# Experts sorted once by pair of experts, in slabs of 128 rows, with the first layer's affine part folded into its weights

**Profile.** How to read it: one execution, slowest core, us unless ns; L and a number is a source line. 1 busy time by engine, 2 the same in 40 slices (tenths; PEclk the granted TensorE clock), 3 DMA queues, 4 the chain that set the end, 5 groups by cost and what they waited for, 6 DMA issues and landing times.

```text
span 2647.8 us, 60492 instructions
## 1 busy us (share of the span) xinstructions
PE 2336.0 (88%) x19087; PEld 2249.3 (85%) x19088; DVE 2157.7 (81%) x6138; ACT 1907.2 (72%) x2436; POOL 2302.5 (87%) x1704
## 2 busy tenths in 40 slices
PE   5738999999999999999999999999407778789996
PEld 5738999999999999999999999999407777689996
DVE  5889999999999999999999999968634444456653
ACT  2678999999999999999999999533104444446553
POOL 4659999999999999999999999967865777778887
PEclk9968999999999999999999999999658998989998
DMA  9100000000000000000000000013155555559885
GB/s 259 60 0 1 0 0 0 0 0 0 0 0 0 0 0 0 0 0 0 0 0 0 0 0 0 1 50 115 41 116 173 176 173 178 167 183 225 207 211 112
DMA packets 159791, 162.16 MB, mean 61 GB/s; under 512 B 17948, under 2 KB 113741, under 8 KB 159712
## 3 DMA queue, kind: packets, MB, share of 16 engines
q1 hardware_dynamic: 126176, 126.98, 15.6%
q0 software_dynamic: 33536, 34.27, 6.4%
HBM read 45.34 MB, written 42.43 MB: 33 GB/s over the span
## 4 chain that ended last, share of the span: by engine, by line
DVE 56%; POOL 18%; issue 14%; PE 7%; DMA 2%; ACT 2%; SPq 0%; POOLq 0%; DVEq 0%; ACTq 0%
DVE pair_stats L639 25%; DVE state L682 18%; POOL sorted_rows L529 8%; DVE state L661 6%; POOL out_dram L569 4%; POOL out_dram L567 4%; PE psum L1264 2%; PE psum L1254 2%; PE psum L1104 2%; DVE it_vars L643 2%; DMA out_dram<-adjT,tokens_out 1%; DVE x_stats L639 1%; POOL row_rstd L481 1%; ACT state L972 1%; PE psum L1094 1%
## 5 line engine op out<-in xcount | busy, mean ns | idle before, releaser
L1104 PEld LDWEIGHTS psum<-w_ffn,turned 128*128 128x128 f32 x7680 | 1009.4, 192 | 36.0
L1104 PE MATMUL psum<-w_ffn,turned 128*128 128x128 f32 x7680 | 1012.9, 275 | 0.0
L508 POOL TENSOR_TENSOR it_rstd<-it_vars,minus_half 128x8 f32<-128x8 f32 x480 | 785.4, 1636 | 0.0
L511 POOL TENSOR_TENSOR state<-state,it_rstd 128x768 f32<-128x768 f32 x480 | 708.1, 1475 | 37.6
L639 DVE BATCH_NORM_STATS2 pair_stats<-state 128x6 f32<-128x256 f32 x1920 | 685.2, 417 | 0.0
L1094 PE MATMUL psum<-ident,state 128*128 128x128 f32 x4352 | 594.7, 280 | 57.8 <-DVE state L678 42.6
L682 DVE SCALAR_TENSOR_TENSOR state<-state,psum 128x1024 f32<-128x1024 f32 x464 | 560.6, 1208 | 0.0
L1094 PEld LDWEIGHTS psum<-ident,state 128*128 128x128 f32 x4352 | 477.0, 142 | 75.1 <-issue 54.3
L957 ACT COPY turned<-psum 128x1024 f32<-128x1024 f32 x480 | 486.0, 1012 | 74.9 <-PE psum L1094 37.2
L967 ACT ACTIVATE state<-state 128x1024 f32<-128x1024 f32 x480 | 512.5, 1068 | 29.2 <-DVE state L678 9.1
L964 ACT ACTIVATE state<-psum 128x1024 f32<-128x1024 f32 x464 | 480.9, 1036 | 0.0
(11 more groups left out here) (183 smaller groups left out, 1908.6 us busy)
## 6 DMA issues: line engine op xcount, KB each, us to landing
w_parts<-w_split SPq DMA_DIRECT2D x144, 512.0 KB
resid<-sorted_rows SPq DMA_DIRECT2D x144, 133.0 KB
resid<-in_x_dram SPq DMA_DIRECT2D x16, 512.0 KB, 7.3
state<-in_adj_dram SPq DMA_DIRECT2D x16, 512.0 KB, 7.3
out_dram<-adjT,tokens_out POOLq DMA_INDIRECT x288
sorted_rows<-state,slot POOLq DMA_INDIRECT x256, 2.3
adjT_dram<-adjT SPq DMA_DIRECT2D x7, 512.0 KB, 2.6
adjT<-adjT_dram SPq DMA_DIRECT2D x7, 512.0 KB, 3.5
```

The lines of the kernel that those rows point to most:

```text
L508: nc.gpsimd.tensor_tensor(it_rstd[s % 8][:, :], it_vars[s % 4][:, :], minus_half[:, 0:TILES], ALU.pow).then_inc(it_pow, 1)
L511: nc.gpsimd.tensor_tensor(values[s][:, 0:POOL_TILES, :], values[s][:, 0:POOL_TILES, :], wide(it_rstd[s % 8][:, 0:POOL_TILES]), ALU.mult).t ...
L1104: last = nc.tensor.matmul(dst[:, t, :], stationary(t), moving(t), start=bias is None and m == 0, stop=m == len(terms) - 1, skip_group_chec ...
```

**Starting point.**

| what | us |
|---|---|
| median of 3 runs | 2649.31 (2648.34 to 2650.12) |
| the profiled execution's own time | 2649.61 |
| its span | 2647.8 |
| TensorE busy in the span | 2336.0 (88%) |
| VectorE busy | 2157.7 (81%) |
| GpSimd busy | 2302.5 (87%) |

**Computes.**

```python
def _L1_ffn_ref(x, Wr, br, ln_g, ln_b, W1, b1, W2, b2):
    xt = x.reshape(N, D)
    probs = jax.nn.softmax(xt @ Wr + br, axis=-1)
    top_p, top_idx = jax.lax.top_k(probs, TOP_K)          # TOP_K = 2
    weights = top_p / top_p.sum(axis=-1, keepdims=True)
    xn = (xt - mu) * jax.lax.rsqrt(var + LN_EPS)
    xe = xn[None, :, :] * ln_g[:, None, :] + ln_b[:, None, :]
    h = jax.nn.gelu(jnp.einsum('end,edh->enh', xe, W1) + b1[:, None, :], approximate=False)
    y = jnp.einsum('enh,ehd->end', h, W2) + b2[:, None, :]   # D = 128, H = 512
    sel = jnp.take_along_axis(jnp.transpose(y, (1, 0, 2)), top_idx[:, :, None], axis=1)
    return (weights[:, :, None] * sel).sum(axis=1)
x = x + _L1_ffn_ref(_layernorm(x, axis=-1), ...)
```

**Change tried.** Tokens are sorted once, by the unordered pair of their two experts (28 pairs), into slabs of 128 rows. A slab is loaded once, normalized and transposed once, and goes through both experts; its two results are summed on the chip and stored once. The gain, the bias and the first bias of each expert are folded into the first weights ahead of the loop: the transposed rows get 1.0 added, and the bias terms stand as a row mean in the weights. The first product is then one fp32 product per chunk. Each pair's empty rows are filled behind its last token: 29 fills of 128 rows, the even ones on SyncE's queue and the odd ones on ScalarE's. GpSimd computes the row scale of each slab. The power ahead of the routing is taken on 8 columns, and the lag of the scatters behind the rows falls from 6 slots to 4. The table of slabs is found with a product on TensorE. In the first layer ScalarE's first states are written in one piece.

```diff
-    SLAB = 256
-    SUBS = SLAB // P
...
+    COUPLES = [(low, high) for low in range(NE) for high in range(low + 1, NE)]
+    PAIRS = len(COUPLES)
+    SLAB = P
...
-    SLABS = (TOKENS + NE * (SLAB - 1)) // SLAB
-    SLABS += -SLABS % 4
+    EACH = 12
+    SLABS = (TOKENS + PAIRS * (SLAB - 1)) // SLAB
+    SLABS += -SLABS % EACH
...
+        w1_in_use = [over_adjT(0, 4)[:, H * q:H * (q + 1)] for q in range(8)]
+        hidden = [by_tile(over_adjT(4, 2)[:, H * j:H * (j + 1)], HC) for j in range(4)]
+        rows_in = [over_adjT(6, 2)[:, ROW * q:ROW * (q + 1)] for q in range(EACH)]
+        turned_T = [over_resid(15, 1)[:, SLAB * j:SLAB * (j + 1)] for j in range(4)]
...
-        psH = [psum[:, 2 + c, 0:SLAB] for c in range(HC)]
-        psY = [by_tile(psum[:, 6 + j, 0:SLAB], SUBS) for j in range(2)]
-        sorted_rows = nc.dram_tensor("sorted_rows", (2 * CHOICE, ROW), F32, kind="Internal").ap()
+        psH = [by_tile(psum[:, 2 + j, :], HC) for j in range(4)]
+        psY = [psum[:, 6 + j, 0:D] for j in range(2)]
...
+        def fill(queue, c):
+            if c < PAIRS:
+                at = queue.value_load(pad_row[0:1, c:c + 1], min_val=c * REGION, max_val=c * REGION + TOKENS)
+                dst = sorted_rows[bass.ds(at, SLAB), :]
+            else:
+                dst = sorted_rows[PAIRS * REGION:PAIRS * REGION + SLAB, :]
+            queue.dma_start(dst, pad[:, :].bitcast(F32)).then_inc(pads_in, 16)
...
             sp.wait_ge(tables_ready, 1)
-            sp.wait_ge(w1_left, NE // 2)
-            for k in range(2):
-                fill(k)
-            for n in range(4):
-                load_weights(n)
-            for n in range(AHEAD):
+            for c in range(0, PAIRS + 1, 2):
+                fill(sp, c)
+            sp.wait_ge(w1_folded, NE)
+            for u in range(8):
+                load_weights(u)
+            sp.wait_ge(pads_in, 16 * (PAIRS + 1))
+            sp.wait_ge(scattered, 16 * STREAMS * TILES)
+            for n in range(4 + AHEAD):
                 load_rows(n)
-            for n in range(2 * SLABS):
-                if n >= 4:
-                    load_weights(n)
-                if n + AHEAD < 2 * SLABS:
+            for n in range(4, SLABS):
+                load_weights(2 * n)
+                load_weights(2 * n + 1)
+                if n + AHEAD < SLABS:
                     load_rows(n + AHEAD)
...
+                        pool.wait_ge(route_step, ROUTE_STEPS * (s - 4) + 1)
+                    nc.gpsimd.tensor_copy(state[s][:, :, TOKEN].bitcast(I32), ids[:, s * TILES:(s + 1) * TILES])
                     pool.wait_ge(x3_var_ready, s + 1)
-                    rsqrt(row_rstd[c][:, :, :].rearrange("p k t -> p (k t)"),
-                          row_vars[c][:, :, :].rearrange("p k t -> p (k t)"), x3_pow, s)
-                    nc.gpsimd.tensor_tensor(halves(state[s][:, :, OFFSET]), of_stats(x1_stats[c], 1),
-                                            halves(row_rstd[c][:, 1, :]), ALU.mult)
-                    nc.gpsimd.tensor_copy(state[s][:, :, SCALE], row_rstd[c][:, 1, :])
-                    nc.gpsimd.tensor_copy(state[s][:, :, TOKEN].bitcast(I32),
-                                          ids[:, s * TILES:(s + 1) * TILES]).then_inc(columns_ready, 1)
+                    nc.gpsimd.tensor_tensor(row_rstd[c][:, :], row_vars[c][:, :], minus_half[:, :], ALU.pow
+                                            ).then_inc(x3_pow, 1)
                 if m is not None:
-                    for t in range(TILES):
-                        scatter(m, t, 0)
+                    scatter(m, range(TILES // 2, TILES))
+            def scale(n):
+                if n >= 4:
+                    pool.wait_ge(rows_normed, n - 3)
+                pool.wait_ge(slab_in[n % EACH], 16 * (n // EACH + 1))
+                nc.gpsimd.tensor_tensor(row_scale[n % 4][:, :], rows_in[n % EACH][:, VAR:VAR + 1], minus_half[:, 0:1],
+                                        ALU.pow).then_inc(scale_pow, 1)
             def store(n):
-                q = n % 4
                 pool.wait_ge(y_ready, n + 1)
-                if n == SLABS:
-                    for j in range(4):
-                        pool.wait_ge(y_stored[j], 16 * SUBS * SLABS // 4)
-                for t in range(SUBS):
-                    target = dict(out=out_rows, in_=y_out[q][:, t, :], in_offset=None,
-                                  out_offset=bass.IndirectOffsetOnAxis(ap=tokens_out[q][:, t:t + 1].bitcast(U32),
-                                                                       axis=0),
-                                  bounds_check=TOKENS - 1, oob_is_err=False)
-                    if n < SLABS:
-                        last = nc.gpsimd.indirect_dma_start(**target)
-                    else:
-                        last = nc.gpsimd.indirect_dma_start(**target, compute_op=ALU.add)
-                    last.then_inc(y_stored[q], 16)
-            second = [(s, t) for s in range(STREAMS) for t in range(TILES)]
-            done = 0
-            for j in range(SLABS):
-                upto = min(len(second), len(second) * (j + 1) // (SLABS - 8))
-                for s, t in second[done:upto]:
-                    scatter(s, t, 1)
-                done = upto
-                store(j)
-            for j in range(SLABS):
-                store(SLABS + j)
+                nc.gpsimd.indirect_dma_start(
+                    out=out_rows, in_=y_out[n % 4], in_offset=None,
+                    out_offset=bass.IndirectOffsetOnAxis(ap=rows_in[n % EACH][:, TOKEN:TOKEN + 1].bitcast(U32), axis=0),
+                    bounds_check=TOKENS - 1, oob_is_err=False).then_inc(y_stored[n % 4], 16)
+            for n in range(4):
+                scale(n)
+            for n in range(SLABS):
+                if n + 4 < SLABS:
+                    scale(n + 4)
+                store(n)
...
+                if k == FOLD_FROM - 1:
+                    dve.wait_ge(x3_ready, 14)
+                    nc.vector.tensor_scalar(fold_wide, fold[:, :].unsqueeze(2).to_broadcast([P, NE, D]), 1.0 / D, None,
+                                            ALU.mult).then_inc(fold_ready, 1)
+                if 0 <= k - FOLD_FROM - 1 < NE // 2:
+                    for e in range(2 * (k - FOLD_FROM - 1), 2 * (k - FOLD_FROM)):
+                        dve.wait_ge(fold_psum, e + 1)
+                        nc.vector.scalar_tensor_tensor(w1_all[:, e, :], w1_all[:, e, :], params[:, e, 0:1], psW[e % 2],
+                                                       ALU.mult, ALU.add).then_inc(w1_folded, 1)
...
-            def split_rows(j, o):
-                dve.wait_ge(slab_32, j + (o + 1))
-                nc.vector.tensor_copy(rows_T[o % 4][:, 0, :], turned_32[o % 2]).then_inc(slab_hi, 1)
-                dve.wait_ge(slab_hi, j + (o + 1))
-                nc.vector.tensor_tensor(rows_T[o % 4][:, 1, :], turned_32[o % 2], rows_T[o % 4][:, 0, :].bitcast(F32),
-                                        ALU.subtract).then_inc(slab_turned, 1)
...
+            def normalize(i, o):
+                rows = rows_in[o % EACH]
+                if o >= 2 or not_first(i):
+                    dve.wait_ge(slab_flip, i * EACH + (o - 1))
+                dve.wait_ge(scale_pow, i * EACH + (o + 1))
+                nc.vector.tensor_scalar(normed[o % 2], rows[:, 0:D], rows[:, MEAN:MEAN + 1], row_scale[o % 4][:, :],
+                                        ALU.subtract, ALU.mult).then_inc(rows_normed, 1)
+            def finish(i, o, again=True):
+                rows, out_at = rows_in[o % EACH], y_out[o % 4]
+                for x in range(2):
+                    e = expert_of(i, o, x)
+                    dve.wait_ge(y_psum, i * (2 * EACH) + (2 * o + x + 1))
+                    nc.vector.tensor_tensor(y_sum[x], psY[x], b2_all[:, bass.ds(e, 1), :].rearrange("p o d -> p (o d)"),
+                                            ALU.add).then_inc(y_biased, 1)
+                    if x == 0 and again:
+                        dve.wait_ge(y_stored[o % 4], i * (4 * EACH) + 16 * (o // 4))
+                    dve.wait_ge(y_biased, i * (2 * EACH) + (2 * o + x + 1))
+                    last = nc.vector.scalar_tensor_tensor(out_at, y_sum[x], rows[:, WEIGHT + x:WEIGHT + x + 1],
+                                                          rows[:, 0:D] if x == 0 else out_at, ALU.mult, ALU.add)
...
+            for c in range(1, PAIRS + 1, 2):
+                fill(act, c)
+            def gelu(i, o):
+                act.wait_ge(hidden_psum, i * (2 * EACH) + (o + 1))
+                if o >= 4 or not_first(i):
+                    act.wait_ge(y_psum, i * (2 * EACH) + (o - 3))
+                nc.scalar.activation(hidden[o % 4], psH[o % 4], ACT.Gelu).then_inc(hidden_ready, 1)
+            def turn(i, o):
+                act.wait_ge(slab_flip, i * EACH + (o + 1))
+                nc.scalar.activation(turned_T[o % 4], psX[o % 2], ACT.Copy, bias=1.0).then_inc(slab_turned, 1)
...
+            def first_product(i, o):
```

(235 more changed lines are left out.)

445 lines of the change are left out of this document (156 added, 289 removed).

**Estimate beforehand.** The prediction took TensorE to bound the expert loop: start at 1980 us, plus 600 for 156 slabs at about 3.85 us, plus 10 for the last store, gives 2590 us, range 2550 to 2645.

**Outcome.** Run time went up by 4.9%.

| what | us |
|---|---|
| median with the change, 8 runs | 2777.25 (2776.12 to 2780.36) |
| median before, 8 runs beside them | 2648.39 (2647.65 to 2650.12) |
| ratio | 1.0488, 95% interval 1.0477 to 1.0500 |
| the profiled execution's own time, its span | 2780.19, 2778.4 |

The account below looks back on a forecast made before the run.

Parts of the forecast that it names:

- TensorE's start in the expert loop: Ahead of the expert loop: TensorE was put to start at 1980 us, 24 us sooner than 2003.81.
- The fills of empty rows: Ahead of the loop: 29 fills, 15 on SyncE, and the first weights follow the tables and are exposed.
- The cost of TensorE's work: Expert loop: per 128-row slab, 16 fp32 products 3.58 us and one transpose 0.11, so 3.69 us.
- With the small losses that I allow for the register loads about 3.85 us: Expert loop: a slab's 3.69 us of TensorE work grows to about 3.85, 600 us for 156 slabs.
- The way to slower that the prediction named: Expert loop: VectorE becomes the bound at 4.3 us a slab, loop 671 us, end 2661; chance of slower 0.07.
- The adding stores and the second-choice scatters: GpSimd's work: scatters fall from 256 to 128 at 0.98 us, and adding stores of 1.57 us each go.
- the saving of waits that the forecast counted on: Expert loop: TensorE's work grows, but its waiting is saved; old 144 units would be 495 us, took about 630.
- The prediction's "about 630" us for the old loop: Expert loop before the change: 144 units at 3.44 us would be 495 us; they took about 630.

**Why the prediction was wrong.**

The forecast was 2590 us, range 2550 to 2645; it was 2777. The main cause of the slowdown is a ring of waits that TensorE goes through once in every slab of 128 rows: it waits for the transpose of rows that VectorE normalizes only after it has finished an earlier slab, and then stands still for another 0.7 to 0.8 us while it reads the next expert's number. With the normalize moved ahead of the finishing, and GpSimd's row scale one slab earlier so that this can work, the same products took 3.68 us a slab instead of 5.17 and the kernel 2545.5 us instead of 2777.3, 0.961 (0.960 to 0.963) of before.

- **TensorE's start in the expert loop.** Forecast 1980 us, measured 1964.0, from 2003.8 before: right in direction, the gain 40 us instead of 24. GpSimd's power fell from 2.95 to 1.69 us a stream and the first-choice scatters ended near 1940 us instead of 1994; what the shorter power and the smaller lag of the scatters each gave was not separated. The fills of empty rows are exposed as forecast: 15.3 us of issuing on SyncE beside 14.1 on ScalarE, then 9.3 for the weights. The 18 fills of before took 18.8 us of issuing, but beside scatters that went on until 1994, so they did not hold up the start. Fills from one queue alone were not tried.
- **The cost of TensorE's work.** Forecast 3.69 us for 16 fp32 products and a transpose; 3.68 was measured once the waits were gone. Right.
- **"With the small losses that I allow for the register loads about 3.85 us": this is the step that failed.** It allowed 0.16 us a slab, named no row for it, and counted nothing for TensorE's wait at the handover from VectorE. So small a loss fits the kernel before, with units of 256 rows. There TensorE was busy for 98.3 of the 100 us from 2400 to 2500 us, and VectorE for 62 (the stretch, its length, busy us of PE, PEld, DVE, ACT and POOL, the granted clock, the DMA share and GB/s):

```profile
2400.00:2500.00 100.00, 98.29 (x841) 96.48 (x840) 62.22 (x224) 63.27 (x144) 83.54 (x55) 1.00 0.91 217
```

In the changed kernel the losses were 1.49 us a slab instead of 0.16, and (5.17 - 3.85) times 156 is 206 us. That is more than the 187 us by which the time missed, as the start came 16 us and the end behind TensorE's last product 3 us better than forecast.
- **What the loss is made of.** VectorE's way from the last second product to the normalized rows takes 1.14 us, which is longer than the one first product of 0.9 us that TensorE has left to do. So its queue runs dry, and the register load (the reading of the expert's number) that stands behind the transpose is no longer hidden. By the traces a slab loses 0.26 us of waiting ahead of the transpose, 0.77 us behind it, and some 0.5 us because the transpose and the second product, started on an empty queue, take 0.33 and 1.15 us instead of 0.11 and 0.89: together 1.5 us. With the register read ahead of the first product, and nothing else changed, the kernel took 2707.1 us, 70 us less. With half of each GELU left out it took 2778.8 us, no less: the waits for ScalarE that the profile names in the gap are not its cause. With GpSimd's earlier row scale alone it took 2777.7 us, and with the normalize moved alone 2846.5 us, as it then waited for GpSimd.
- **The way to slower that the prediction named.** VectorE as the bound at 4.3 us a slab, 2661 us in all, named the right engine and the wrong mechanism. VectorE was busy for 30% of the loop; it was late and not full. No sum of its durations could find that, only its order.
- **What the change took away.** The adding stores and the second-choice scatters are gone, as forecast, and the tail behind TensorE's last product shrank from 23 us (2625.0 to 2647.8) to 7 (2771.3 to 2778.4).

The sum closes. The start came 40 us sooner and the tail is 16 shorter. TensorE's stretch grew from 621 us (2003.8 to 2625.0) to 807, by 186; of that some 79 are the work itself (156 times 3.68, 574, against 144 times 3.44, 495), and what goes beyond the work, the waits, grew from 126 to 233 us. With the normalize and the row scale both moved, TensorE was busy for all of the 500 us from 2000 to 2500, so the saving of waits that the forecast counted on was there to be had. 186 - 40 - 16 = 130 us, and the spans differ by 130.6. (The prediction's "about 630" us for the old loop is 621 by the trace.)

On the register load, the Trainium skill (Perfetto Trace Analysis, Sequencer Loop) says that an engine's sequencer pushes engine instructions into a queue, while it starts executing control instructions itself, in microcode. The runs fit this if the register load is such a control instruction, which none of them shows by itself: the same load costs nothing where products are queued ahead of it (no gap in the loop that took 3.68 us a slab), and TensorE stands for 0.77 us where a wait has emptied the queue.

The Trainium skill (Perfetto Trace Analysis, Identifying Dependency Chains) sends the reader to the semaphores that an instruction waits on. Here that was needed: the views named the GELU for 99.5 us of TensorE's waits between 2000 and 2700 us, and the run with half of it left out showed that none of it was the cause.

**What to carry to other kernels.**

A smaller tile leaves less work to hide each handover (here 0.9 us of product against 1.14 us of VectorE): list, for each item, what every in-order queue does between receiving its input and releasing the next, and put what another engine waits for at once (the normalize) ahead of what is needed only later (the finishing). When moving an instruction up in one queue, follow its own inputs too: here a lead of four slabs on GpSimd turned from ample to one too few, and the same move made the kernel 69 us slower or 232 us faster according to it. Whether a gap belongs to the engine that a view names can be tested by making that engine's work shorter.

**What the runs showed of the hardware.**

A register load from on-chip memory is dear where it stands in the open: TensorE stood for 0.77 us behind a transpose where the load came next, and with the load moved up that gap was gone. On VectorE's queue, in the run with the normalize moved alone, the critical chain has pieces of 0.30 and 0.58 us for such loads, each followed by one of 0.19. There are 24 loads in a round of the loop (12 slabs) on each of the two engines, and whether they are hidden decided 70 us on TensorE alone.

The folding of the first weights ran at the lower of TensorE's two clocks (1.2 and 2.4 GHz): from 1895 to 1925 us, with 33 records that kept TensorE busy for 25 us, the granted clock was 0.50. It had been 0.64 from 1850 to 1900 us, with TensorE busy for 34 of 50.

```profile
1895.00:1925.00 30.00, 25.14 (x33) 6.94 (x33) 12.77 (x43) 0.21 (x1) 20.39 (x23) 0.50 0.14 48
```

The columns are the stretch, its length, busy us (instructions) of PE, PEld, DVE, ACT and POOL, the granted clock, the DMA share and GB/s. Each pair of records on 512 columns took 2.0 us there. VectorE's table of slabs stands behind the folding in its queue: the last slots were there at 1907.9 us and the table began at 1922.5. What an earlier table would bring was not tried.
